# A scan kernel with one addition per group left out, a shorter logarithm, and one product moved from VectorE to GpSimd

## The diff under test

It has four parts. The last chain operation of a group (block 0's second decay product) is no longer followed by an addition: it moves to the next group as `last_step` and writes the product straight into the state, and the term that the addition put in is made up for by doubling the first 32 columns of `half32`. TensorE's spread of delta for block 0 now waits for `last_step` instead of the chain's 16th operation. The small logarithm becomes one parabola times e: two VectorE operations less, one ScalarE operation more. And delta*u of the next tile is made by GpSimd, at the end of group 4, instead of by VectorE.

```diff
-        CPER = 16
+        CPER = 15
...
+                    if gi == 4 and not T.last:          # GpSimd, end of the group
+                        nb = 1 - T.buf
+                        pool.wait_ge(soft_vec, T.at(DSTEPS, 2 * DSTEPS))
+                        nc.gpsimd.tensor_tensor(du[:, nb, :, :], delta[:, nb, :, :], u[:, nb, :, :],
+                                                ALU.mult).then_inc(delta_ok, 1)
...
                 if not lead:                            # TensorE, spread_delta
-                    pe.wait_ge(chain, T.at(CPER * GROUPS, CPER * (more - 1) + USED[q]))
+                    pe.wait_ge(outer, T.at(GROUPS, more))
...
-                    fn(sp_u[:], sp_u[:], ACT.Square, scale=-0.5, bias=logc[:, 5:6]).then_inc(soft_act, 1)
+                    fn(sp_u[:], sp_u[:], ACT.Square, scale=-RISE, bias=logc[:, 5:6]).then_inc(soft_act, 1)
+                    after(4)
+                    fn(sp_u[:], sp_u[:], ACT.Identity, bias=logc[:, 6:7]).then_inc(soft_act, 1)
...
-                    nc.vector.tensor_scalar(sp_e[:], sp_e[:], SMALL, None, ALU.min).then_inc(soft_vec, 1)
+                    stt(out=sp_u[:], in0=sp_e[:], scalar=SMALL, in1=sp_u[:],
+                        op0=ALU.min, op1=ALU.mult).then_inc(soft_vec, 1)
                 if n == 1:
-                    stt(out=sp_u[:], in0=sp_u[:], scalar=7.0 / 18, in1=sp_e[:],
-                        op0=ALU.add, op1=ALU.mult).then_inc(soft_vec, 1)
...
-                if n == 3:
-                    stt(out=sp_u[:], in0=sp_u[:], scalar=1.0, in1=sp_e[:],
-                        op0=ALU.subtract, op1=ALU.mult).then_inc(soft_vec, 1)
...
-            def outer_block(T, gi, more):
+            def last_step(T, gi, more):
                 at = (gi - 1) % GROUPS
-                dve.wait_ge(chain, T.at(CPER * GROUPS, CPER * more))
-                tt(S[:, at % 2, 0, :], moved[:, (at + 7) % 2, :], g[:, at % 2, 0, :], ALU.add).then_inc(outer, 1)
+                dve.wait_ge(exp_done, T.at(BLKS * GROUPS, BLKS * more))
+                tt(S[:, at % 2, 0, :], dec[:, 0, :], Y[:, 0, :], ALU.mult).then_inc(outer, 1)
...
-                    if soft:
-                        delta_step(T, nb, 1, 5)
...
-                    k.after(m)
-                    dve.wait_ge(exp_done, T.at(BLKS * GROUPS, BLKS * gi + BLKS))
-                    assert k.step(tt(f[7], a[0], y0, ALU.mult)) == USED[0]
...
+    d["half32"][:, 0:32] *= 2
```

More of the change, by code:

```diff
@@ L1 @@
+import math
 import concourse.bass as bass
@@ L81, in two_layer_program @@
         eps = sb("eps", [P, 1])
-        logc = sb("logc", [P, 6])
+        RISE, MID, REST = math.sqrt(0.3275552771), -0.7631784827, 0.8092182177
+        logc = sb("logc", [P, 7])
         arena = sb("arena", [P, ARENA])
@@ L230, in two_layer_program @@
         LEAD, PER = 18, 19
-        DSTEPS = 5
+        DSTEPS, SOFT = 3, 6
         NORM_AT = [0, CC + 9, 2 * CC + 18]
@@ L234, in two_layer_program @@
         NORMS = 3
-        CPER = 16
+        CPER = 15
         BOTH = {3: 10, 2: 13, 1: 15, 0: 16}
-        USED = {3: 7, 2: 10, 1: 13, 0: 16}
+        USED = {3: 7, 2: 10, 1: 13}
         BOTH = {3: 9, 2: 12, 1: 15}
@@ L852, in after @@
                 def after(n):
-                    act.wait_ge(soft_act, T.at(5, 5 * more + n))
+                    act.wait_ge(soft_act, T.at(SOFT, SOFT * more + n))
                 if part == 0:
@@ L1176, in delta_step @@
                 if n == 0:
-                    dve.wait_ge(soft_act, T.at(5, 5 * more + 5))
-                    nc.vector.tensor_scalar(sp_e[:], sp_e[:], SMALL, None, ALU.min).then_inc(soft_vec, 1)
+                    dve.wait_ge(soft_act, T.at(SOFT, SOFT * more + SOFT))
+                    stt(out=sp_u[:], in0=sp_e[:], scalar=SMALL, in1=sp_u[:],
+                        op0=ALU.min, op1=ALU.mult).then_inc(soft_vec, 1)
                 if n == 1:
-                    stt(out=sp_u[:], in0=sp_u[:], scalar=7.0 / 18, in1=sp_e[:],
-                        op0=ALU.add, op1=ALU.mult).then_inc(soft_vec, 1)
-                if n == 2:
                     stt(out=delta[:, buf, :, :], in0=delta[:, buf, :, :], scalar=0.0, in1=du[:, buf, :, :],
                         op0=ALU.max, op1=ALU.add).then_inc(soft_vec, 1)
+                if n == 2:
+                    stt(out=delta[:, buf, :, :], in0=delta[:, buf, :, :], scalar=logc[:, 2:3], in1=sp_u[:],
+                        op0=ALU.subtract, op1=ALU.add).then_inc(soft_vec, 1)
                 if n == 3:
-                    stt(out=sp_u[:], in0=sp_u[:], scalar=1.0, in1=sp_e[:],
-                        op0=ALU.subtract, op1=ALU.mult).then_inc(soft_vec, 1)
[L1188 to L1191, removed]
                     tt(du[:, buf, :, :], delta[:, buf, :, :], u[:, buf, :, :], ALU.mult).then_inc(delta_ok, 1)
@@ L1230, in tile_steps @@
                     s, a, x = [[v[:, n, :] for n in range(BLKS)] for v in (S[:, gi % 2, :, :], dec, g[:, gi % 2, :, :])]
-                    f = [moved[:, (gi + n) % 2, :] for n in range(CPER)]
+                    f = [moved[:, n % 2, :] for n in range(7)]
                     y0, y1 = Y[:, 0, :], Y[:, 1, :]
@@ L1238, in tile_steps @@
                     if gi or not T.first:
-                        k.after(-1)
+                        k.after(-3)
                     m = k.step(tt(f[1], a[1], x[0], ALU.mult))
                     if gi or not T.first:
-                        outer_block(T, gi, gi)
+                        k.after(0)
+                        last_step(T, gi, gi)
                     k.after(m)
@@ L1263, in tile_steps @@
                     m = k.step(tt(s[3], f[3], x[3], ALU.add))
-                    if soft:
-                        delta_step(T, nb, 1, 3)
                     k.after(m)
@@ L1268, in tile_steps @@
                     assert m == USED[3]
-                    if soft:
-                        delta_step(T, nb, 1, 4)
                     k.after(m)
@@ L1512, in _ @@
             dve.memset(gns[:], 0.0).then_inc(consts, 1)
-            for n, value in enumerate((-SMALL, 1.0 + SMALL, 0.0, 0.0, SMALL, SMALL / 2 - 1.0 / 3)):
+            for n, value in enumerate((-SMALL, 1.0 + SMALL, 0.0, 0.0, SMALL, RISE * (SMALL + MID), REST)):
                 dve.memset(logc[:, n:n + 1], value)
@@ L1532, in one_image @@
                 T = Tile(image * TILES, TILES, 0)
-                outer_block(T, 0, 0)
+                dve.wait_ge(chain, T.at(CPER * GROUPS, 0))
+                last_step(T, 0, 0)
                 gate(T, 1, 1, 0)
```

## What the kernel has to compute

```python
delta = jax.nn.softplus(dts + b_dt)
def step(hst, inp):
    d_t, u_t, B_t, C_t = inp
    dA = jnp.exp(d_t[:, :, None] * A)
    hst = dA * hst + (d_t * u_t)[:, :, None] * B_t[:, None, :]
    y_t = jnp.einsum('bdn,bn->bd', hst, C_t)
    return (hst, y_t)
...
y = y1 + y2[:, ::-1]          # forward scan plus reversed scan
```

## Where the time went without the edit

| what | value |
|---|---|
| median of 3 runs | 9583.1 us (9581.6 to 9587.73) |
| the profiled execution | 9580.26 us, its span 9578.5 us |
| busy over the span: TensorE / VectorE / ScalarE / GpSimd | 7040.4 / 7592.3 / 3213.0 / 5306.8 us |
| stretch 2400 to 4090 us (1690 us, scan of the second image): TensorE / VectorE / ScalarE / GpSimd | 1115.09 / 1560.90 / 657.80 / 1300.34 us |
| granted TensorE clock in that stretch, as a share of full speed | 0.64 |
| stretch 4090 to 4790 us (second layer): VectorE | 337.02 of 700 us |

### Profiler output for the unedited kernel

How to read it: one execution, slowest core, us unless ns; L and a number is a source line. 1 busy time by engine, 2 the same in 40 slices (tenths; PEclk the granted TensorE clock), 3 DMA queues, 4 the chain that set the end, 5 groups by cost and what they waited for, 6 DMA issues and landing times. The chain is left out here.

```text
span 9578.5 us, 79532 instructions
## 1 busy us (share of the span) xinstructions
PE 7040.4 (74%) x14768; PEld 2263.9 (24%) x14768; DVE 7592.3 (79%) x11580; ACT 3213.0 (34%) x4647; POOL 5306.8 (55%) x4102
## 2 busy tenths in 40 slices
PE   6666666799666666679966666667996666666899
PEld 1111111244111111124411111113441111111344
DVE  6999999842799999984279999998427999999841
ACT  3333433212433433321243343332124334333222
POOL 5778778100578778810058787881006887888000
PEclk6666666899666666689966666668996666666899
DMA  4555555100455555510045555551005555555000
GB/s 133 154 153 151 148 157 153 53 8 16 126 155 153 153 151 154 151 49 8 16 130 157 153 151 154 153 153 42 8 16 138 155 153 148 156 154 152 34 8 18
DMA packets 363788, 1071.60 MB, mean 112 GB/s; under 512 B 43056, under 2 KB 61880, under 8 KB 361400
## 3 DMA queue, kind: packets, MB, share of 16 engines
q1 hardware_dynamic: 363448, 1068.36, 40.8%
HBM read 992.69 MB, written 75.50 MB: 112 GB/s over the span
## 5 line engine op out<-in xcount | busy, mean ns | idle before, releaser
L451 POOL TENSOR_TENSOR arena<-arena 128x512 f32<-128x512 f32 x2048 | 2741.9, 1370 | 2224.7 <-DMA arena<-scr 2211.4
L442 POOL TENSOR_TENSOR arena<-arena 128x512 f32<-128x512 f32 x2048 | 2597.1, 1268 | 1359.3 <-DVE arena L1223 463.5
L524 PE MATMUL p_six<-arena,w_spread 32*128 32x512 f32 x1024 | 968.4, 1043 | 1717.3 <-DVE p_six L1302 1714.0
L892 ACT ACTIVATE p_six<-arena,a_neg 128x512 f32<-128x512 f32 x1536 | 1032.2, 689 | 1472.8 <-DVE p_six L1267 688.8
L543 PE MATMUL p_y<-arena,gather 128*32 128x512 f32 x4096 | 894.0, 940 | 176.5 <-POOL arena L442 175.6
L524 PEld LDWEIGHTS p_six<-arena,w_spread 32*128 32x128 f32 x1024 | 230.8, 279 | 2157.6 <-DVE p_six L1302 2142.0
L874 ACT ACTIVATE arena<-p_misc 128x512 f32<-128x512 f32 x512 | 305.6, 597 | 1156.1 <-PE p_misc L518 907.4
L1464 DVE TENSOR_TENSOR arena<-arena,img 128x512 f32<-128x512 f32 x64 | 44.1, 693 | 735.8 <-ACT arena L1052 735.8
L518 PE MATMUL p_misc<-arena,copy_b 32*128 32x512 f32 x512 | 517.9, 1112 | 124.1 <-ACT arena L874 118.8
L518 PE MATMUL p_misc<-arena,copy_c 32*128 32x512 f32 x512 | 527.5, 1131 | 107.0 <-ACT arena L874 106.6
L1241 DVE TENSOR_TENSOR p_six<-p_six,arena 128x512 f32<-128x512 f32 x512 | 355.6, 695 | 279.9 <-ACT p_six L892 155.5
(11 more groups left out here) (164 smaller groups left out, 12539.5 us busy)
## 6 DMA issues: line engine op xcount, KB each, us to landing
arena<-scr SPq DMA_DIRECT2D x1536, 512.0 KB, 4.7
arena<-scr SPq DMA_DIRECT2D x512, 256.0 KB, 4.9
scr<-arena SPq DMA_DIRECT2D x448, 128.0 KB, 3.6
xt<-in_x_pair SPq DMA_DIRECT2D x64, 256.0 KB, 4.8
arena<-in_x SPq DMA_DIRECT2D x4, 4096.0 KB, 12.5
out<-arena SPq DMA_DIRECT2D x32, 512.0 KB, 2.7
wx<-in_block SPq DMA_DIRECT2D x8, 1920.0 KB, 8.6
c_dsc<-in_dsc SPq DMA_DIRECT2D x1, 768.0 KB
```

Of the source, the lines that this page charges most:

```text
L442: nc.gpsimd.tensor_tensor(S[:, gi % 2, q, :], S[:, gi % 2, q, :], crep[:, buf, q, :], ALU.mult).then_inc(w_ready, 1)
L451: nc.gpsimd.tensor_tensor(g[:, gi % 2, q, :], du_s[:, q, :], brep[:, q, :], ALU.mult).then_inc(g_done, 1)
L524: mm(dec[:, q, :], w_spread[QS[q], gi % GPH, :], delta[QS[q], buf, gi // GPH, :], start=True, stop=True).then_inc(delta_mm, 1)
L892: fn(dec[:, q, :], src, ACT.Exp, scale=a_neg[:, gi:gi + 1]).then_inc(exp_done, 1)
```

## A guess before measuring

VectorE was taken to set the pace in the scans, its gain mostly turning into waits. The group terms summed to -0.3 us a tile, 20 us in all, taken as about 40: 9540 us, range 9340 to 9660.

## Measured

Change in run time: +0.89%.

| kernel | median us | runs | ratio to before (95% interval) |
|---|---|---|---|
| before | 9585.42 | 4 (9581.6 to 9588.01) | |
| changed | 9670.56 | 4 (9667.04 to 9672.76) | 1.0089 (1.0071 to 1.0106) |

The account below looks back on a forecast made before the run.

Parts of the forecast that it names:

- the small gain of VectorE per group (0.6 us): VectorE, each group: one operation less saves about 0.65 us of pace; most of VectorE's gain was expected to become waits.
- Groups 0 to 2 gain 0.6 us each: Groups 0 to 2 of a tile: each shorter by 0.6 us, together -1.8 us a tile.
- Group 3, forecast at +2.5: Group 3: TensorE's spread about 1.2 us later and an added ScalarE operation of 1.15 us delay VectorE, some +2.5 us.
- Group 4, forecast at -4.6: Group 4: VectorE loses delta*u, a three-operand step, a short minimum and the group's one operation, about 4.6 us gained.
- Group 5, forecast at +1.0: Group 5: GpSimd's product comes ahead of block 0's weighing, which the state sum and VectorE wait for, some +1 us.
- Groups 6 and 7, forecast at +2.6 together: Groups 6 and 7: first operations already waited for ScalarE, so the later spread reaches VectorE, +1.3 us each.
- The strongest way to the other side: Group 1, previous tile's outputs evacuated ahead of the decays: it also loses the 1.2 us, time about 9640 us.

## Review

### Why the prediction was wrong

The forecast was 9540 us, in a range from 9340 to 9660, and faster with a chance of 0.55. The kernel took 9670.56 us against 9585.42.

The main cause of the loss is the place of a wait in TensorE's list. With the last product of a group moved into the next group, TensorE's spread of delta for block 0 starts 1.34 us after a group's first operation instead of at or before it, and the small products behind it in the list wait too. ScalarE must evacuate these before it makes the decays for the next group, and VectorE waits for the decays: 139.6 us in 1200 ahead of a group's first operation, against 32.8 before. With the spread put behind the first small product of each group, and everything else of the change kept, the kernel took 9259.55 us, 411 us less than the changed kernel and 3.3% less than the kernel before. In group 3 the order alone does it, for TensorE's granted clock was 0.50 there before the change, after it and with the new order. In group 2 the later wait also brought the low clock (1.00 before, 0.50 after), and it is the low clock that carries most of the growth, by the numbers of the second and third points below.

Point by point:

- That the small gain of VectorE per group (0.6 us) would be eaten by TensorE's later spread was right. With only the chain's last product moved (the addition left out, the spread waiting for the moved product) the kernel took 9874.09 us, against 9581.57 before.
- The step that failed was "Groups 0 to 2 gain 0.6 us each". Group 0 did (-0.61), group 1 did not (-0.06), and group 2 grew by 3.06 us. This is 4.2 us a tile in the wrong direction for three groups (-1.8 forecast, +2.39 measured). I had listed group 2 among those without an evacuation ahead of the decays, yet it has three: the step sizes and two products made from them. Before the change they fitted with little to spare: ScalarE waited 0.78 us for VectorE ahead of the group's last exponential, which ended at 1052.63 us, and the next group began at 1053.75, so some 1.9 us of slack met 4.35 us of delay in the step sizes and another 0.55 in the two products made from them. In that tile the group grew by 3.13 us.
- The forecast also took TensorE's durations as fixed. In group 2 the spread and the step sizes took 2.00 and 3.61 us to their successors instead of 1.05 and 1.93, at the lower clock level: 2.63 of the 4.35 us by which the evacuation of the step sizes came later. Only 1.72 us are the later wait itself, less than the slack. One group bears this out: where TensorE happened to keep the high clock (0.97) behind the same late spread, in the first tile of the third image of a kernel with added matmuls, group 2 took 11.26 us; in the changed kernel the same group took 14.57.
- Group 3, forecast at +2.5, grew by 2.30. The moved product alone gave +1.09, and the shorter logarithm with delta*u on GpSimd alone gave +0.76. The terms, a spread later by 1.2 us and an operation of 1.15 us on ScalarE, were sized well.
- Group 4, forecast at -4.6, fell by 4.84.
- Group 5, forecast at +1.0, grew by 0.65. GpSimd's product took 2.35 us there and held up the state sum, as forecast: VectorE waited 11.9 us for it in 11 tiles, 1.1 us each, where it had not waited before. With the logarithm and delta*u changed alone, the group grew by 1.28.
- Groups 6 and 7, forecast at +2.6 together, grew by 1.37. Group 6 was in part luck: with the moved product alone it grew by 1.61 us, in the changed kernel by 0.48.
- The strongest way to the other side was seen at 9640 us, but in the wrong group: group 1 lost its gain only, group 2 made the difference. The fourth image is an exception: there, in the second to fifteenth tile, group 1 grew by 1.25 us and group 2 by 1.77, with the same length of a tile.

The terms other than groups 0 to 2 sum to -0.52 us measured against +1.5 forecast (groups 3 to 7), so they erred to the slow side; the one wrong step outweighed them.

What stays open is what the clock costs over the whole kernel, for no run held it at one level. With added matmuls that keep TensorE at work in the wait the kernel took 9673.06 us: in its first image group 2 shrank by 1.34 us and group 1 grew by 1.40, with the higher clock on other stretches. The single group at the high clock is an observation, in one execution.

### What to carry to other kernels

When an operation is moved later on the engine that sets the pace, look at who waits for it in an engine that works a list in order, and at what stands behind that wait in the list; the first things behind it pay, even if the waiting instruction itself has slack. Go through each stage of the period by name with its own chain of evacuations: the same later wait left group 0 its gain of 0.61 us and made group 2 longer by 3.06. Ask also at which clock TensorE will run behind a longer wait; here a 1.72 us later start became 4.35 us. If the late instruction is not needed soon, put it behind the others: here a change of order in one list turned a loss of 85 us into a gain of 322.

### What the runs showed of the hardware

TensorE's mean granted clock over 300 to 1500 us hardly moved with its work. These are the rows of that stretch for the changed kernel and for the one with added matmuls (length, busy time and instructions of TensorE, its weight loads, VectorE, ScalarE, GpSimd; then the granted clock, the DMA share and GB/s):

```profile
300.00:1500.00 1200.00, 800.93 (x1566) 205.04 (x1566) 1026.58 (x1557) 472.46 (x679) 959.79 (x739) 0.65 0.56 150
```

```profile
300.00:1500.00 1200.00, 874.77 (x1716) 233.13 (x1716) 1026.84 (x1556) 473.17 (x680) 960.42 (x739) 0.65 0.56 150
```

TensorE was busy for 74 us more, and the granted clock stayed at 0.65 of full speed; the fast stretches lay in other groups. The Trainium skill, "TensorE: Matmul & The Clock Gate", section "What's actually happening", says that activity is what releases the throttle. Here 74 us of added activity in 1200 released no more of it on the mean.

GpSimd's four products made during group 4 took 8.36 us before (from 1067.62 us) and 7.92 after the change (from 1086.53 us), against 4.95 in most groups. In group 4 VectorE runs operations with two operands in SBUF between them, in the other groups nearly always one operand lies in PSUM. The Trainium skill, "GPSIMD Engine Reference", section "Specifications", says that GpSimd shares its SBUF interfaces with VectorE and contends with such operations; the trace agrees. It is not always GpSimd that loses: in the kernel before, the weighing that ran beside VectorE's delta*u product took its usual 1.26 us, and VectorE's product took 1.90 us, against 1.22 us for one of the same size with an operand in PSUM.
